# Inputs turned before they are split, and causal scores without the masked quarter, in a two-layer token mixer

**Profile.** One profiled execution on the slowest core, in us unless ns is written; L12 is line 12 of the kernel. 1 busy time (PEld: TensorE's weight loads), 2 busy tenths in 40 slices (PEclk: granted clock), 3 DMA queues, 4 the chain that ended last, 5 costly groups with the idle time before them and its releaser, 6 DMA issues. The chain is left out here.

```text
span 1090.7 us, 21455 instructions
## 1 busy us (share of the span) xinstructions
PE 1003.3 (92%) x7940; PEld 844.7 (77%) x7940; DVE 847.3 (78%) x2313; ACT 596.9 (55%) x1794; POOL 358.8 (33%) x280
## 2 busy tenths in 40 slices
PE   1499999999999999999995899997899999879998
PEld 1368778777777777787774789997788888779998
DVE  7688888888888888887788876683677777478884
ACT  1456556556556466465452556553555666455654
POOL 2364464565555554444324212211111111011110
PEclk9699999999999999999997899998899999989999
DMA  7965546446446454000001800000100000000000
GB/s 174 221 121 113 97 78 117 90 85 116 83 92 116 74 101 87 1 1 1 1 1 10 239 2 1 2 5 18 52 2 3 2 3 2 2 8 23 29 31 29
DMA packets 25298, 60.92 MB, mean 56 GB/s; under 512 B 3446, under 2 KB 16363, under 8 KB 24812
## 3 DMA queue, kind: packets, MB, share of 16 engines
q0 software_dynamic: 7056, 38.54, 18.5%
q1 hardware_dynamic: 18140, 21.02, 7.9%
HBM read 56.11 MB, written 3.15 MB: 54 GB/s over the span
## 5 line engine op out<-in xcount | busy, mean ns | idle before, releaser
L637 PE MATMUL ring<-w,xs 128*128 128x512 f32 (+1 forms) x640 | 165.9, 381 | 1.0 <-DVE xs L359 0.6
L516 ACT ACTIVATE probs<-s_ps,nmax 128x128 f32<-128x128 f32 x384 | 140.9, 430 | 7.9 <-DVE nmax L371 7.9
L637 PEld LDWEIGHTS ring<-w,xs 128*128 128x128 f32 x640 | 113.0, 191 | 29.2 <-DVE xs L359 7.2
L643 PE MATMUL o_ps<-g,probs_t 128*128 128x192 f32 x768 | 132.8, 330 | 0.9 <-ACT probs_t L510 0.9
L510 ACT ACTIVATE probs_t<-ring 128x512 f32<-128x512 f32 x96 | 50.6, 598 | 147.2 <-PE ring L626 147.2
L643 PEld LDWEIGHTS o_ps<-g,probs_t 128*128 128x128 f32 x768 | 126.8, 193 | 1.3 <-issue 1.3
L1193 PE MATMUL hid_ps_f<-xs_f,w 128*128 128x256 f32 x768 | 121.5, 290 | 6.2 <-DVE xs_f L948 6.2
L1112 ACT ACTIVATE gf_f<-hid_ps_f,b 128x256 f32<-128x256 f32 x192 | 79.7, 466 | 82.3 <-PE hid_ps_f L1195 81.9
L1193 PEld LDWEIGHTS hid_ps_f<-xs_f,w 128*128 128x128 f32 x768 | 108.0, 195 | 6.8 <-issue 3.8
L254 POOL TENSOR_TENSOR rstd<-mv,nhalf 128x1 f32<-128x1 f32 x32 | 55.4, 1732 | 172.6 <-DVE mv L324 172.6
L268 POOL TENSOR_TENSOR probs<-probs,rinv 128x1536 f32<-128x1536 f32 x32 | 88.1, 2753 | 52.2 <-DVE rinv L379 52.2
(11 more groups left out here) (190 smaller groups left out, 2156.2 us busy)
## 6 DMA issues: line engine op xcount, KB each, us to landing
wte_acc<-in_wte POOLq DMA_DIRECT2D x49, 768.0 KB, 9.7
cls_a<-in_a SPq DMA_DIRECT2D x10, 576.0 KB, 10.1
out<-h SPq DMA_DIRECT2D x16, 192.0 KB, 2.0
x_pad<-in_x SPq DMA_DIRECT2D x2, 1152.0 KB, 31.1
raw<-in_ffn_w SPq DMA_DIRECT2D x4, 384.0 KB, 7.3
g<-in_w_o SPq DMA_DIRECT2D x1, 1152.0 KB, 9.9
g<-in_w_o SPq DMA_DIRECT2D x2, 576.0 KB, 14.4
probs<-in_w_o SPq DMA_DIRECT2D x1, 1152.0 KB, 21.7
```

Of the source, the lines that this page charges most:

```text
L516: ins = nc.scalar.activation(probs[:, q, i, :], s_ps[:, j, L * (i % HG):L * (i % HG) + L], ACT.Exp, bias=nmax[:, q, i:i + 1], scale=-1.0, ...
L637: nc.tensor.matmul(ring[b][:, 0:hi - lo], stack[i], w5[:, i, lo:hi], start=(i == 0), stop=False)
L643: ins = nc.tensor.matmul(o_ps[:, 0:D], probs_t[:, j, :], g[q][:, D * j:D * j + D], start=(j == 0), stop=(j == H - 1))
```

**Timings so far.**

| | us |
|---|---|
| median of 3 runs | 1090.9 (1088.76 to 1092.34) |
| profiled execution, its time | 1092.5 |
| profiled execution, its span | 1090.7 |
| busy over the span: TensorE / VectorE / ScalarE / GpSimd | 1003.3 / 847.3 / 596.9 / 358.8 |
| busy from 200 to 420 us (mixing, 1116 matmul instructions) | 220.00 / 189.45 / 131.42 / 117.76 |
| busy from 850 to 1091 us (end of the second attention, second feed-forward) | 224.72 / 170.42 / 138.93 / 27.77 |

**Reference program.**

```python
xn = _layernorm(x, ln_w)
Q = xn[:, None, :, :] * W_qk[None, :, None, :]              # 12 heads
attn = einsum("bhse,bhte->bhst", Q, Q) / sqrt(192)
attn = softmax(where(causal, attn, -inf))
out = einsum("bhst,bhte->bhse", attn, xn - mean(wte))
out = (out / arange(1, 129)[:, None]).transpose(0, 2, 1, 3).reshape(32, 128, 12 * 192)
h = h + out @ W_o.T
...
h = h + gelu(layernorm(h) @ W1 + b1) @ W2 + b2              # 192 -> 768 -> 192
```

**Change tried.** The normalised input is turned whole, in two blocks of 128 channels (0 to 127, and 128 to 191 twice), and split after the turn: ScalarE copies the high part from PSUM, VectorE subtracts it from what lies in PSUM. The weights are held in three blocks instead of five. Heads 2 and 3 of every group of four have their queries exchanged by halves, so that the scores of the first 64 queries against the last 64 keys are left out: a bank of four heads is computed in four blocks of 64 queries. The attention product of those heads is done in two halves of 64 queries. The feed-forwards turn and split in the same way.

```diff
-            def transpose_xn(k, q, used, back2):
-                pe.wait_ge(xn_lo, 2 * k + 2)
-                wait_bank(0, used)
-                for i in range(3):
-                    ins = nc.tensor.transpose(ring[0][:, L * i:L * i + L].bitcast(F32R), xn[q][:, L * i:L * i + L],
-                                              identr[:])
...
                 for c in range(2):
-                    for part in range(2):
-                        at = (D, L)[c] * part + (0, 2 * D)[c]
-                        ins = nc.tensor.matmul(o_ps[:, L * c:L * c + L], xn[q][:, at:at + L], identr[:],
-                                               start=(c == 0 and part == 0), stop=(c == 1 and part == 1),
-                                               skip_group_check=True)
+                    ins = nc.tensor.transpose(o_ps[:, L * c:L * c + L], xn[q][:, L * c:L * c + L], ident[:])
...
+            def score_block(j, part, x, y, start):
+                rows, queries, lo, keys = ((EARLY, LATE, 2, L), (LATE, LATE, 0, L), (EARLY, EARLY, 0, 64),
+                                           (LATE, EARLY, 2, 64))[part]
+                dst = s_ps[rows, j, :].rearrange("p (h l) -> p h l", h=HG)
+                return nc.tensor.matmul(dst[:, lo:lo + 2, 0:keys], x[:, queries], y[:, lo:lo + 2, 0:keys], start=start,
+                                        stop=not start, skip_group_check=True)
...
                 for j in range(3):
...
-                    nc.tensor.matmul(s_ps[:, j, :], xt[q][:, 0, :],
-                                     ys[:, HG * j:HG * j + HG, :].rearrange("p h l -> p (h l)"), start=True, stop=False)
-                for j, (at, lo) in enumerate(((0, 0), (64, 0), (0, HG))):
-                    nc.tensor.matmul(s_ps[:, j, :], xt[q][at:at + 64, 1, :],
-                                     ys_half[at:at + 64, lo:lo + HG, :].rearrange("p h l -> p (h l)"), start=False,
-                                     stop=True).then_inc(s_ready, 1)
+                    for part in range(4):
+                        score_block(j, part, xt[q][:, 0, :], ys[:, HG * j:HG * j + HG, :], True)
+                for banks in ((0, 1), (2,)):
+                    for part in range(4):
+                        for j in banks:
+                            at, lo = HALF[j]
+                            ins = score_block(j, part, xt[q][at:at + 64, 1, :], ys_half[at:at + 64, lo:lo + HG, :], False)
...
             def attend(k, q):
-                for j in range(H):
-                    ins = nc.tensor.matmul(o_ps[:, 0:D], probs_t[:, j, :], g[q][:, D * j:D * j + D], start=(j == 0),
-                                           stop=(j == H - 1))
+                for j in (0, 1, 4, 5, 8, 9):
+                    nc.tensor.matmul(o_ps[:, 0:D], probs_t[:, j, :], g[q][:, D * j:D * j + D], start=(j == 0),
+                                     stop=False, skip_group_check=True)
+                for j in (2, 3, 6, 7, 10, 11):
+                    for rows, queries in ((EARLY, LATE), (LATE, EARLY)):
+                        ins = nc.tensor.matmul(o_ps[rows, 0:D], probs_t[:, j, queries], g[q][:, D * j:D * j + D],
+                                               start=False, stop=(j == H - 1), skip_group_check=True)
...
             def low_part(k, q):
-                dve.wait_ge(xn_hi, 2 * k + 2)
-                nc.vector.scalar_tensor_tensor(xn[q][:, D:2 * D], hc[:, q], rstd2[:, q:q + 1], f32(xn[q][:, 0:D]),
-                                               ALU.mult, ALU.subtract).then_inc(xn_lo, 1)
...
-            def take_xs(k, q):
-                dve.wait_ge(xs_in_bank, k + 1)
-                nc.vector.tensor_copy(xs[q][:].rearrange("p a b -> p (a b)"), ring[0][:, 0:3 * L]).then_inc(bank_free[0], 1)
+                dve.wait_ge(xs_hi_ready, k + 1)
+                nc.vector.tensor_tensor(xs_lo[q][:].rearrange("p c l -> p (c l)"), o_ps[:, 0:2 * L],
+                                        f32(xs_hi[q][:]).rearrange("p c l -> p (c l)"), ALU.subtract).then_inc(xs_lo_ready, 1)
...
             def step(k, q, ahead2, ahead1, back1, back2):
...
                 if ahead1:
-                    take_xs(k + 1, 1 - q)
+                    low_part(k + 1, 1 - q)
...
                 inverse_sum(k, q)
-                if ahead2:
-                    low_part(k + 2, q)
...
             def take_xt(k, q):
...
+                nc.scalar.activation(xs_hi[q][:].rearrange("p c l -> p (c l)"), o_ps[:, 0:2 * L],
+                                     ACT.Copy).then_inc(xs_hi_ready, 1)
...
             def transpose_x(u, q):
...
                 for i in range(PAIR):
-                    for s in range(3):
-                        ins = nc.tensor.transpose(x_ps[i][:, L * s:L * s + L].bitcast(F32R),
-                                                  xn[q][:, i, L * s:L * s + L], identr[:])
-                    ins.then_inc(x_in_bank, 1)
+                    for c in range(2):
+                        at = T2 * c + L * i
+                        ins = nc.tensor.transpose(x_ps[q][:, at:at + L], xf[q][:, i, L * c:L * c + L], ident[:])
+                ins.then_inc(x_in_bank, 1)
```

More of the change, by code:

```diff
@@ L32 @@
 HJ = HID // 128
-STACKS = ([(0, 128, 0)], [(128, 192, 0), (0, 64, 64)], [(64, 192, 0)])
+STACKS = ([(0, 128, 0)], [(128, 192, 0), (128, 192, 64)])
+W1_HI, W1_ENDS, W1_LO = 0, 1, 2
 def load_feed_forward(sp, io, keep, name, loaded):
@@ L46, in load_feed_forward @@
     return n + 2
-FF_LOADS = 6
+FF_LOADS = 5
 SCALE = float(D) ** -0.5
@@ L86, in mixing_phase @@
         wqk = sb("wqk", [L, 2, H])
-        nreg = sb("nreg", [L, 1])
-        mask = sb("mask", [L, L])
+        nreg = sb("nreg", [L, H])
+        mask = sb("mask", [L, 2, L])
         conv = [sb(f"conv{g}", [DC + 1, 2, QUAD, L]) for g in range(2)]
@@ L97, in mixing_phase @@
         hc = sb("hc", [L, 2, D])
-        xn = [sb(f"xn{q}", [L, 2 * D + 2 * L], F32R) for q in range(2)]
-        xs = [sb(f"xs{q}", [L, 3, L], F32R) for q in range(2)]
+        xn = [sb(f"xn{q}", [L, 2 * L]) for q in range(2)]
+        xs_hi = [sb(f"xs_hi{q}", [L, 2, L], F32R) for q in range(2)]
+        xs_lo = [sb(f"xs_lo{q}", [L, 2, L], F32R) for q in range(2)]
         xt = [sb(f"xt{q}", [L, 2, L]) for q in range(2)]
@@ L113, in mixing_phase @@
         nneg = sb("nneg", [L, 1])
[L114 removed]
+        wo_sum = sb("wo_sum", [L, 3, D])
         wte_sum, fix = ypre, ytmp
@@ L133, in mixing_phase @@
         halo_set = sem("halo_set")
+        s_cleared = sem("s_cleared")
         identr_ready = sem("identr_ready")
@@ L150, in mixing_phase @@
         hc_ready = sem("hc_ready")
-        xn_hi = sem("xn_hi")
-        xn_lo = sem("xn_lo")
-        xs_in_bank = sem("xs_in_bank")
+        xn_ready = sem("xn_ready")
         xt_in_bank = sem("xt_in_bank")
-        xs_ready = sem("xs_ready")
+        xs_hi_ready = sem("xs_hi_ready")
+        xs_lo_ready = sem("xs_lo_ready")
         xt_ready = sem("xt_ready")
@@ L185, in mixing_phase @@
         wte_v = io["wte"][0:WPIECE * L * WR, :].rearrange("(n p r) d -> n p (r d)", p=L, r=WR)
-        WO_ROWS = ([(0, 128, 0)], [(128, 192, 0), (0, 64, 64)], [(64, 192, 0)])
-        raw = [g[0][:, :], g[1][:, :], probs[:].rearrange("p a h l -> p (a h l)")[:, 0:GW]]
+        WO_ROWS = ([(0, 128, 0)], [(128, 192, 0), (128, 192, 64)])
+        WO_LOADS = 3
+        raw = [g[0][:, :], g[1][:, :]]
         POOL_IMAGES = 16
@@ L213, in mixing_phase @@
         G_COLS = [(j * BANK, min((j + 1) * BANK, GW)) for j in range(5)]
+        HI, LO, ENDS = 0, 1, 2
         @block.sync
@@ L431, in _ @@
             ln2_b(0, 0)
-            convolve(1, 7, 9)
+            convolve(1, 7, TAP_STEPS)
+            dve.wait_ge(wqk_sq, 2)
+            scale_0(0, 0)
             low_part(0, 0)
[L434 to L437, removed]
             ln1_a(1, 1)
@@ L441, in _ @@
             ln2_b(1, 1)
-            dve.wait_ge(w_in, 16 * 4)
+            dve.wait_ge(w_in, 16 * WO_LOADS)
             dve.wait_ge(w_hi, 1)
-            nc.vector.tensor_tensor(w5[:, 3, :], raw[0], f32(w5[:, 0, :]), ALU.subtract).then_inc(w_lo, 1)
+            nc.vector.tensor_tensor(w3[:, LO, :], raw[0], f32(w3[:, HI, :]), ALU.subtract).then_inc(w_lo, 1)
+            dve.wait_ge(w_hi, 2)
+            nc.vector.tensor_tensor(w3[64:128, ENDS, :], raw[1][64:128], f32(w3[64:128, ENDS, :]),
+                                    ALU.subtract).then_inc(w_lo, 1)
             convolve(2, 0, 6)
@@ L448, in sum_heads @@
             def sum_heads(i):
-                rows = 64 if i == 3 else L
-                src = f32(w5[0:rows, (0, 2, 3, 4)[i], :]).rearrange("p (h d) -> p d h", h=H)
-                nc.vector.tensor_reduce(wo_sum[0:rows, i, :], src, AX.X, ALU.add).then_inc(wo_summed, 1)
+                src = f32(w3[:, i, :]).rearrange("p (h d) -> p d h", h=H)
+                nc.vector.tensor_reduce(wo_sum[:, i, :], src, AX.X, ALU.add).then_inc(wo_summed, 1)
             def add_fix(images):
@@ L563, in _ @@
             relu(1)
-            act.wait_ge(w_in, 16 * 4)
```

(173 more changed lines are left out.)

71 lines of the change are left out of this document (28 added, 43 removed).

**Forecast.** TensorE was taken to set the pace of mixing, with VectorE's turn allowing the gain but no more. Mixing 36 us, feed-forwards 6 us and start-up about 1 us sum to 43 us less: 1,048 us, range 1,026 to 1,072.

**Effect.** Run time went down by 4.1%.

The changed kernel takes 1046.39 us (median, 1044.87 to 1047.43), the kernel before 1090.47 us: a ratio of 0.9594 with a 95% interval of [0.9574, 0.9615], 44 us less. The profiled execution of the changed kernel took 1044.87 us, with a span of 1043.1 us.

The account below looks back on a forecast made before the run.

Parts of the forecast that it names:

- The gain per image: Mixing: TensorE and VectorE's turn both estimated at 15.3 us an image; about 1.2 us on 30 images, 36 us.
- the feed-forwards: Feed-forwards: a pair turns with four transposes instead of six, saving 0.2 us on 32 pairs, 6 us.
- halves run side by side: Scores in mixing: paired 64-column blocks run together, 384 slots per bank instead of 512, saving up to 1.1 us an image.
- other products, 32 columns wide: The 72 class-token products, starting 54 ns apart though each lasts 326 ns, taken to show that such blocks run together.
- the allowance for short blocks and more weight loads: Scores in mixing: short blocks and four times as many weight loads cost something; 0.8 us taken as the saving.
- Turning the input: Mixing on TensorE: two fp32 transposes replace seven turning products of 0.8 us, saving 0.6 us an image.
- the halved attention product: Attention product in mixing: six heads cut into pairs of halves, same columns, more instructions, plus 0.1 us.
- The strongest way to the other side: 64-column halves run one after another: scores grow 2.2 us, attention 1.9 us an image, about 1,200 us; slower 0.06.
- VectorE's removed split: VectorE in mixing loses a 2.64 us split, mostly waiting for GpSimd's 2.75 us normalisation; the convolution step would wait instead.
- Start-up gives about 1 us: Start of the kernel: a saving of about 1 us, added to the sum.

**Why the prediction was right in sum, and where its terms were off.**

The prediction was 1,048 us, 43 us less than before; 1046.39 us were measured, 44 less. The direction and the mechanism were right; four of the terms were not the right size, and that they cancelled to within 2 us is luck. The gain per image came out 8 us under the forecast and the feed-forwards 3 us, while the start and the end of mixing, which the sum held at 1 us and at nothing, gave 16 us.

- **The main cause.** Mixing was held by two chains of nearly equal length, TensorE's work for an image (16.53 us from scores to scores, with no wait of its matmuls from 100 to 400 us) and VectorE's turn with its waits for GpSimd (16.54 us, with no wait for TensorE). The change shortened both, and only that made an image 15.56 us: 28 of the 47.6 us between the two profiled spans (1090.7 and 1043.1 us; between the medians it is 44). Computing the masked quarter again, which lengthened TensorE's work alone, made an image 16.63 us and the kernel 1077.26 us. Putting VectorE's two old subtractions back, with TensorE's work left short, made an image 16.34 us and the kernel 1065.71 us.
- **The scores: halves run side by side.** The prediction took it from other products, 32 columns wide, that started 54 ns apart while each lasted 326. The 326 ns alone would not have shown it: undivided products of 192 columns last as long and start 163 ns apart (24 in 3.90 us); the 54 ns do. The reading was right, and the allowance for short blocks and more weight loads was not needed: the scores fell by 1.08 us instead of the 0.8 that were taken, and the full set of columns cut into halves took 4.57 us against 4.58 undivided. Turning the input gave 0.55 us with the pointwise product in front of it (0.6 forecast), the halved attention product cost 0.15 (0.1 forecast). The strongest way to the other side, that halves run one after another, did not come about.
- **The gain per image was oversized: 1.2 us on 30 images, 36 us in all, against 0.97 on 29, 28 us.** The prediction gave both engines 15.3 us. TensorE's own work was less: 16.53 less 1.08 and 0.55, plus 0.15, is 15.05 us, and in the kernel with two small reorderings (ScalarE's first copy of the value products earlier, VectorE's subtraction later), at 1033.2 us, its early images took 15.06. But VectorE's turn was 15.49, and TensorE lost 0.5 us an image by waiting for ScalarE to empty a bank; that wait was not in the sum. It fits the rows that TensorE gets from the transposed probabilities to the value products in 2.16 us instead of 2.71, while ScalarE has one copy more (0.44 us) to make before it empties that bank. With ScalarE's copy moved ahead alone the kernel took 1043.37 us, with VectorE's subtraction moved alone 1047.59, with both 1033.2: two limits of 15.56 and 15.49 us, either hiding the other. With both moved, VectorE's shortened turn of 15.15 us is the limit.
- **VectorE's removed split gave only part of its length, as forecast.** Of its 2.64 us most was waiting for GpSimd, and the convolution step behind it took over the wait: 3.10 us instead of 0.74. Yet that part could not be spared: with the subtractions put back the turn was 16.34 us instead of 15.49, and the kernel took 19.3 us more.
- **"Start-up gives about 1 us" was the step that failed: it gave 10.7.** The prediction looked at engines; at the start the kernel waits for weights. The new layout needs three loads of the output weights instead of four, so ScalarE's copies begin at 25.45 us instead of 33.47, and one copy of 2.1 us is gone. With the fourth load alone put back the kernel took 1051.04 us (1049.01 to 1054.59), 4.7 more; the rest of the 10.7 was not taken apart.
- **The end of mixing was left out of the sum and gave 5.5 us.** VectorE sums the weight blocks over the heads there, on the path to the end, and there is one block less: one summation of 4.1 us remains at that point where two took 8.05. About 1 us more is TensorE's clock. Before, the last attention product took 6.73 us, after TensorE had waited 3.17, 1.47 and 0.89 us, at a mean granted clock of 0.61 (0.50, the lower level of 1.2 GHz, from 580 to 585 us), and VectorE then waited 0.97 us for it; in the changed kernel it took 4.3 us at 1.00, and VectorE did not wait. Both are read from rows; no run tried them.
- **The feed-forwards were oversized: 6 us forecast, about 2.7 measured** (0.7 and 2.0). A turn of a pair did become shorter, by 0.17 us in the first (0.53 to 0.36, start to the next group) and by 0.11 in the second (0.47 to 0.36), where 0.2 was forecast. On 16 pairs that is nearly all of the 2.0 us of the second; in the first most of 2.7 us was lost, and why was not tried.

**What to carry to other kernels.**

Where two engines each carry a full turn per image, compare both turns before pricing a cut: a busy engine without waits does not prove that it alone sets the pace (TensorE had none, and yet its shorter work alone left 16.34 us of 16.53), and a cut counts only down to the longest other chain, waits between its operations included. Look also at what a smaller operand saves outside the loop: here one weight load less (4.7 us in a run of its own) and one summation less (4.0 us, read from rows) were each worth more than the change in both feed-forwards (2.7 us). An operation that mostly waits, once removed, can pass its wait to the next one on its engine, as the 2.64 us split did to the convolution step.

**What the runs showed of the hardware that was not expected.**

fp32 scores in blocks of 64 columns, two instructions each, ran in pairs at no loss that the rows show: 48 instructions of 256 columns took 4.57 us where 12 of 512 took 4.58. And VectorE's convolution step, with two SBUF tensors as inputs, was held up for as long as GpSimd's 2.75 us multiplication ran (3.10 us against 0.74), while the same step right after the old subtraction took 0.73.
